# Layers 2 and 3 as one chain of 128 slots, each of two quads of heads and a few expert tiles

**Profiler page.** One profiled execution on the slowest core, in us unless ns is written; L12 is line 12 of the kernel. 1 busy time (PEld: TensorE's weight loads), 2 busy tenths in 40 slices (PEclk: granted clock), 3 DMA queues, 4 the chain that ended last, 5 costly groups with the idle time before them and its releaser, 6 DMA issues.

```text
span 3388.2 us, 40240 instructions
## 1 busy us (share of the span) xinstructions
PE 2448.5 (72%) x9792; PEld 1364.7 (40%) x9793; DVE 1620.3 (48%) x4173; ACT 1001.9 (30%) x3220; POOL 887.2 (26%) x891
## 2 busy tenths in 40 slices
PE   5888889983477678868687787866866846776462
PEld 2555555552354333433334334433433423333241
DVE  2444444442344455555445555545545545665442
ACT  2333333330112234323233342322422412332110
POOL 2555555552222311210302101031021031121313
PEclk7999999995688788888778898877977967877676
DMA  5111111301011100100100000010000010010112
GB/s 192 41 40 49 58 58 58 135 8 37 26 36 38 38 14 19 30 15 9 53 4 28 13 19 21 6 32 15 24 22 14 15 31 18 22 30 17 35 55 56
DMA packets 110910, 121.45 MB, mean 36 GB/s; under 512 B 16300, under 2 KB 83054, under 8 KB 109422
## 3 DMA queue, kind: packets, MB, share of 16 engines
q1 hardware_dynamic: 98526, 95.15, 8.5%
q0 software_dynamic: 12288, 25.19, 2.6%
HBM read 56.84 MB, written 63.44 MB: 35 GB/s over the span
## 4 chain that ended last, share of the span: by engine, by line
PE 55%; DVE 15%; issue 11%; POOL 10%; ACT 5%; DMA 1%; another core or an unknown queue 1%; DVEq 1%; SPq 0%; POOLq 0%; ACTq 0%
PE up L736 8%; PE D L651 7%; PE Y L831 7%; PE up L810 6%; PE B L632 4%; PE Y L745 3%; PE A L616 3%; POOL list L1458 3%; PE up L616 3%; PE up L820 2%; DVE xn L1019 2%; PE D L563 2%; ACT prob L906 2%; DVE nmax L1050 2%; PE up L813 2%
## 5 line engine op out<-in xcount | busy, mean ns | idle before, releaser
L1430 POOL TENSOR_TENSOR vare<-moments,eps 128x4 f32<-128x4 f32 x64 | 13.1, 205 | 1396.4 <-DVE moments L1010 1396.0
L651 PE MATMUL D<-probT,va 128*32 128x512 f32 x512 | 290.9, 662 | 60.9 <-DVE ao L1071 60.9
L563 PE MATMUL D<-const,xn 128*128 128x128 f32 x256 | 65.9, 407 | 356.8 <-DVE xn L1019 356.8
L1504 POOL TENSOR_TENSOR hid<-tg,uc 112x512 f32<-112x512 f32 x192 | 247.3, 1288 | 283.1 <-ACT uc L949 224.5
L1270 DVE SCALAR_TENSOR_TENSOR tg<-tg,up 112x512 f32<-112x512 f32 x192 | 131.7, 686 | 317.6 <-ACT tg L945 317.6
L745 PEld LDWEIGHTS Y<-wd,hid 112*128 112x128 f32 x1536 | 212.4, 202 | 124.6 <-issue 86.7
L831 PEld LDWEIGHTS Y<-wd,hid 128*128 128x128 f32 x1536 | 204.5, 206 | 143.6 <-issue 121.7
L1469 POOL DMA_INDIRECT ytmp<-list,pos_back x192 | 185.1, 964 | 292.9 <-DVE pos_back L1194 190.6
L906 ACT ACTIVATE prob<-A,nmax 128x128 f32<-128x128 f32 x512 | 181.3, 366 | 267.6 <-DVE nmax L1050 115.1
L831 PE MATMUL Y<-wd,hid 128*128 (+1 forms) x1536 | 234.5, 300 | 30.9 <-DVE x L1356 12.9
L906 ACT ACTIVATE prob<-up,nmax 128x128 f32<-128x128 f32 x512 | 181.4, 369 | 239.4 <-PE B L632 172.7
(11 more groups left out here) (174 smaller groups left out, 4375.9 us busy)
## 6 DMA issues: line engine op xcount, KB each, us to landing
list<-xn SPq DMA_DIRECT2D x21, 1536.0 KB, 9.4
uc<-list SPq DMA_DIRECT2D x240, 64.0 KB
list<-uc SPq DMA_DIRECT2D x240, 64.0 KB, 1.5
ctxT<-in_ctxT SPq DMA_DIRECT2D x32, 192.0 KB, 2.4
list<-xn,pos_now POOLq DMA_INDIRECT x192
ytmp<-list,pos_back POOLq DMA_INDIRECT x192
wg<-in_wg SPq DMA_DIRECT2D x1, 2304.0 KB, 17.5
wu<-in_wu SPq DMA_DIRECT2D x1, 2304.0 KB, 22.5
```

What stands on the lines that cost most here:

```text
L563: mm = pe.transpose(D[:, t * P:(t + 1) * P], rows[:, t, :], ident)
L651: mm = pe.matmul(D[r, :], va[:, t, r], probT[:, q % 2, :, :].rearrange("p i q -> p (i q)"), start=True, stop=True)
L1504: pool.tensor_tensor(hid[0:rows, i % HRING, :], tg[0:rows, i % 2, :], uc[0:rows, i % 2, :], ALU.mult).then_inc(hid_ready.sem, 1)
```

**Starting point.**

- time, median of 3 runs: 3384.65 us (3383.18 to 3394.57)
- the profiled execution: 3390.2 us, of which the span is 3388.2 us
- busy, share of the span: PE 72%, PEld 40%, DVE 48%, ACT 30%, POOL 26%
- mean granted clock of PE: 0.82
- DMA: 121.45 MB, mean 36 GB/s

**Computes.**

```python
x = x + _L2_xattn_ref(_layernorm(x, axis=-1), ctx_768, ctx_768, ...)   # 16 heads of 8, 128 keys a block
x = x + _L2_ffn_ref(_layernorm(x, axis=-1), ...)                       # the 2 best of 8 experts, and shared ones
x = x + _L3_xattn_ref(_layernorm(x, axis=-1), ctx_768, ...)            # 16 heads of 8
x = x + _L3_ffn_ref(_layernorm(x, axis=-1), ...)                       # the 2 best of 8 experts
```

**Patch.** Layers 2 and 3 are no longer blocks. The 16 pairs of layer and group form a chain (`CHAIN`), and each has 8 slots of two quads. In slot S the attention of one group (`now`) runs, beside the work after attention of the group behind it, the work before attention of the group ahead, and as many tile turns as `SPAN` gives to the slot. All loops are written out. The kernel after has these other changes, all in one:

- Expert weights are laid out anew in DRAM during layer 0 (`relay`), and each tile loads its expert's weights (512, 768 or 321 KB) into a ring of 5; before, they lay in SBUF.
- `tile_up` holds the weights still and streams the rows, in chunks of 128 hidden units. So the hidden rows come out transposed already; `transpose_hidden` and the copies after it are gone, and a turn has three parts.
- The probabilities are no longer multiplied by the inverse sums. The inverse sums of a block's 16 heads are spread by one product (`spread_sums`) and multiply the picked heads.
- ACT copies all transposed quads and spreads the keys (before: DVE); the second layer norm and the projections use the bank X, third of the hidden banks, which the hidden transposes have left.
- Tiles of all rounds are numbered through, so the pipeline runs empty only at the end of a segment.

```diff
-NORM2 = [7, 7, 24, 24, None]
-TURNS = {2: [0, 1, 2, 4, 5, 6, 7, 8, 9, 10, 11, 27, 28, 29, 30, 31, 32, 33],
-         3: [0, 1, 2, 5, 6, 7, 8, 9, 10, 11, 12, 13, 14, 15]}
-DEPTH = 4
+DEPTH = 3
+BEHIND = RING + DEPTH
+WRING = 5
...
+SEGMENTS = [ROUTED[0], ROUTED[1], SHARED[0], ROUTED[2], SHARED[1], ROUTED[3], ROUTED[4], ROUTED[5]]
...
+PAIRS = QUADS // 2
+CHAIN = [(K, g) for K in (2, 3) for g in range(GROUPS)]
+SPAN = {1: (-6, 24), 2: (24, 42), 3: (42, 56), 4: (57, 74), 5: (74, 88), 6: (105, 136)}
+SLOTS = range(-9, PAIRS * len(CHAIN) + PAIRS)
...
+        def slot_turns(S):
+            out = []
+            for k, (s0, s1) in SPAN.items():
+                turns = turns_of(k)
+                out += [turn for i, turn in enumerate(turns) if s0 + i * (s1 - s0) // len(turns) == S]
+            return [], out
...
+            def load_weights(n):
...
+                if r >= WRING:
+                    m = max(k for k in range(n) if ROUTED_NO[k] == r - WRING)
+                    sp.wait_ge(tile_y_read if TILES[m][0] == 3 else tile_y, m + 1)
+                sp.dma_start(w_tile[:, r % WRING, 0:WIDTH[L]], wts[L][bass.ds(e * P, P), :])\
...
+                for c in range(HIDDEN[L] // P):
+                    mm = pe.matmul(bank_g[:, c * P:(c + 1) * P], w[:, c * P:(c + 1) * P], rows, start=True, stop=True)
...
+            def slot(S):
+                now, behind, ahead, r = around(S)
+                last, _, _, rl = around(S - 1)
+                first, second = slot_turns(S)
+                if now:
+                    scores(*now, r)
+                if last:
+                    transpose_probs(*last, rl, 0)
...
+                if last:
+                    transpose_probs(*last, rl, 1)
...
+                tile_turns(second)
+                if last:
+                    weigh_values(*last, rl)
...
+                pe.wait_ge(exp_done.sem, exp_done.at(K, g, 2 * r))
...
+                if last:
+                    evacuate_probs(*last, rl, 0)
+                if now:
+                    exponentials(*now, r, 0)
...
+                if now:
+                    exponentials(*now, r, 1)
+                tile_turns(first)
+                if last:
+                    evacuate_probs(*last, rl, 1)
```

More of the change, by code:

```diff
@@ L408, in staged, with turns_of @@
[L408 to L415, removed]
-        def up_of(b, j):
-            return G if tile_layer(b, j)[0] == 2 or j % 2 == 0 else U
-        def pair(b, j):
-            return j if BLOCKS[b][2] == 2 else j - routed[b]
-        def run(first, trip, before_block, step, eng):
+        def turns_of(k):
+            a, b = FIRST[k], FIRST[k + 1]
+            inside = lambda n: n if a <= n < b else None
+            return [(inside(n - DEPTH), inside(n), inside(n - 1)) for n in range(a, b + DEPTH)]
@@ new lines, in step_slots @@
+        def step_slots(i):
+            turns = turns_of(0)[11 * i:11 * (i + 1)]
+            phases = PRE_LEN[1]
+            for p in range(phases):
+                yield [turn for k, turn in enumerate(turns) if k * phases // len(turns) == p], p
+        def slot_turns(S):
[4 more added lines that the diff above has]
+            return [], out
@@ new lines, in tile_turns, with step, slot @@
+            def tile_turns(turns):
+                for _, _, up_ in turns:
+                    if up_ is not None:
+                        tile_hidden(up_)
+            def step(g):
+                if g < STEPS:
+                    for p in range(PRE_LEN[1]):
+                        pre(1, g, p)
+                    return
+                for turns, p in step_slots(g - STEPS):
+                    pre(1, g, p)
+                    tile_turns(turns)
+            def slot(S):
+                now, behind, ahead, r = around(S)
+                last, _, _, rl = around(S - 1)
+                first, second = slot_turns(S)
+                if last:
+                    evacuate_probs(*last, rl, 0)
+                if now:
+                    exponentials(*now, r, 0)
+                if r == 3 and ahead:
+                    evacuate_norm(*ahead, LN1)
+                if r == 5 and ahead:
+                    spread_keys(*ahead)
+                if now:
+                    exponentials(*now, r, 1)
+                tile_turns(first)
+                if last:
+                    evacuate_probs(*last, rl, 1)
+                if r == 3 and behind:
+                    evacuate_norm(*behind, LN2)
+                if r == 4 and ahead:
+                    read_queries(*ahead)
+                if r == 4 and behind:
+                    exp_logits(*behind)
+                if r == 6 and ahead:
+                    read_values(*ahead)
+                tile_turns(second)
@@ L1415, in _, with end @@
+            def end():
+                turns = turns_of(7)
+                for g in range(GROUPS):
+                    tile_turns(turns[11 * g:11 * (g + 1)])
+                    recall(4, g)
+                    combine(4, g)
+            run(lambda: first_group(dve, pre), trip, step, slot, end, dve)
         @block.gpsimd
```

1146 lines of the change are left out of this document (616 added, 530 removed).

**Effect.** Faster: a run takes 13.9% less time than it did.

The changed kernel takes 2916.6 us in the median of 4 runs (2914.4 to 2920.7), against 3386.3 us (3383.2 to 3394.6): a ratio of 0.861, 95% interval 0.859 to 0.863. The forecast was 2995 us. From here on totals are medians, and stretches, slots and waits are read from one profiled execution each.

The account below looks back on a forecast made before the run. No engine is full: outside the attention, where TensorE is the bound, engines work one at a time. 895 + 210 + 45 + 1575 + 34 + 239 = 2998, forecast 2995 us; range 2850 to 3260.

Parts of the forecast that it names:

- The stages: Outside the chain: to 895 us unchanged, layer 1 210, start 45, tail 34, last round and gathers 239.
- The base slot: Two quads' attention in the chain, a closed loop through PE and ACT's second copy: mean 7.3 us, 128 slots, 934.
- the first rival: In each slot the two products with the values do not overlap: 168 us more, 3163; chance 23%.
- The sum of the chain: Layers 2 and 3: 934 + 144 + 267 at full clock, +200 for clock, 30 for gathers and tables: 1575 us.
- 9 us, x 16: Extra time each group adds to its slots, such as r = 3 +4 and r = 5 +2.5: 144 us in all.
- my sign: Expected in the changed profile: slots with three layer-2 turns take 14 to 16 us.
- The clock: Chain clock kept at the mean of 0.83, low level in 34% of the time: +200 us.
- Weights and the last round: 768 KB loads take about 3 us, hidden; in the last round SyncE's three DMAs take 3.6 us a tile.
- late loads: Each of the 152 routed turns in the chain waits 1.5 us for its load: 230 more, 3225; chance 10%.
- the starved ring: Ring starves TensorE, value products one after another, low level in 80% of time: chain 2070, time 3490; chance 12%.
- the clock did not gain: Rival for the chain: fewer long waits, low level in 10%: chain 1434, time 2854; chance 10%.
- my mark for "wrong": Prediction is wrong if slots without tile take over 11 us, or TensorE's main wait in the chain is a DMA.

Follow-up runs that it names:

- copy_on_dve: Changed kernel with the second copy of the transposed probabilities moved from ACT to DVE, behind the two maxima: 2904.9 us, ratio 0.858.
- split_wait: Changed kernel where a layer-2 tile's gate product waits only for the first gate step, the up product for the second: 2879.8 us, ratio 0.851.
- half_first: Changed kernel with half of a slot's tile turns placed between the two transposes, ahead of ACT's second copy: 2851.1 us, ratio 0.842.
- best: Changed kernel with half_first, split_wait, last-round weight loads issued by ACT, and last-round gather rows named ahead of the turns: 2786.4 us, ratio 0.821.
- serial_values: Changed kernel with both products with the values writing the same 32 rows, so they cannot overlap: 2966.6 us, ratio 0.876.
- idle_passes: Changed kernel with 16 idle TensorE passes of 128 columns in each of the 17 slots without tile: 2921.0 us, ratio 0.861.
- few_loads: Changed kernel loading weights for only the first five tiles of a round, the others using the ring's old weights: 2854.7 us, ratio 0.843.

**Why the prediction was right, point by point.**

**The stages** came out one by one: to 895 nothing; layer 1 and the start of the chain 249 (255 forecast); the tail 34 (34); the end 239 (239). Nearly all that is missing to 2998 is in the chain: 1502, not 1575.

**The base slot** is shown: 7.1 us even with a tile (7.3), 9.7 at the low clock (9.8). What it waits for is ACT's queue, as copy_on_dve shows. **The two products overlap**, so the first rival's condition did not come; its price was too high besides (50 us, not 168): I left out that more work lifts the clock, from 0.56 to 0.78 without tiles.

**The sum of the chain** was off at its two ends. By stretch, with the forecast's own terms (7.3 a slot, 1.13 for the group and, where tiles stand, 0.63 for projections without cover, then the turns; times 1.15 for the clock; 0.23 for gathers; laid out so, the rows add up to 1579):

| stretch | slots | forecast | measured |
|---|---|---|---|
| layer 1 | 24 | 271 | 237 |
| shared | 36 | 387 | 383 |
| layer 2 | 28 | 509 | 508 |
| none | 17 | 168 | 162 |
| layer 3 | 23 | 244 | 213 |

The 34 and 31 us of layers 1 and 3 are most of the 73. By group, forecast and measured: 90 each for groups 0, 1 and 2, and they took 67, 86 and 84; 74 for the seven slots of group 13, and 73; 85 each for groups 14 and 15, and 79 and 61 (to one slot after its last score). So the step that failed is "9 us, x 16", with the work without cover and the clock laid evenly on top. The chain's first group has no group behind it, and its last none ahead, so a good part of the work that these terms stand for is not there, and their clock is 0.95 and 0.94. These two make 47 of the 73 us; what in them is work and what is clock, no run separates.

In a full group the total is 2 to 7 us below the forecast, but not at the forecast's places. In groups 2 and 14 the fourth slot is 8.8 and 7.9 over the base of 7.1, and the sixth 8.5 and 6.6 (forecast 4 and 2.5); the third, fifth and seventh add next to nothing (forecast 2.5 together). The second and the eighth, for which I had no term, add 0.3 to 5.5, mostly in the waits of the last section.

The shared stretches agree by luck: 30 us of their 383 are waits that nobody forecast (last section). The layer-2 stretch agrees only in its sum, 18.2 a slot. Slots with three turns were to take 14 to 16 us by my sign and took 18.1 in the mean (10 to 23). I counted TensorE's passes, not the ring through the pair of banks (split_wait: 30 us here) nor turns queued behind copies (half_first: 42; both together 59 in best). My other charges must have been too dear by as much; one is the clock, laid at 0.83 where 0.90 and 0.87 were granted.

**The clock** of the chain is the 0.83 that I kept. But I laid its loss evenly, and it runs from 0.90 beside layer-2 tiles to 0.56 without tiles. The 75 us for a group without tiles (74.6 and 77.7) are thus right by two errors: I reckoned them at the mean clock, with extras that are too dear. The Trainium skill ("TensorE: Matmul & The Clock Gate", Part 1) has the low clock as the default that activity lifts; serial_values and idle_passes agree, from 0.56 to 0.78 and 0.91.

**Weights and the last round:** hidden, and SyncE-bound, both shown by few_loads. An issue takes 1.1 us, not 1.2: 3.3 a tile, and with the stops 146 us for 40 results, 3.7 each (3.6 forecast).

**The rivals:** late loads and the starved ring did not come; the clock did not gain. No slot without tile is over 11.7 us, and two of 17 are over 11: my mark for "wrong" was set on all of them.

**What to carry to other kernels.**

Where independent chains go through in-order queues, lay the filler work in front of the instruction that waits longest, not behind it: here the place of one turn of two or three is worth 66 us, and in the slot shown the gap also cost clock. Price the first and the last item of a pipeline apart: they have only one neighbour. Count a stretch of short work items as a ring through their banks first, and only then as busy time. And before pricing a lost overlap, ask what the busier engine's clock gives back.

**What was not expected of the hardware.**

In the shared stretches most even-numbered slots of a group take 13 to 17 us, the others mostly 7 to 8. The fourth and the sixth have their reason in TensorE's waits: there it waits for picked heads and for ACT's copies of a norm (L623) and of the keys (L760). In the second or the eighth slot ACT and DVE idle on events that lie long behind the matmul records which should have caused them; slot 31, the eighth of group 3:

```profile
1449.17 0.66 PE L715 MATMUL B<-const,prob 128*128 128x128 f32 x4
1454.17 0.69 DVE L1212 TENSOR_REDUCE nmax<-up 128x4 f32<-128x512 f32 x1 [0.70 <-remote]
1454.22 0.60 ACT L1043 ACTIVATE probT<-B 128x512 f32<-128x512 f32 x1 [6.61 <-remote]
```

The transposes' records end at 1449.83, and the copy that waits for them alone starts 4.4 us later; in the trace, their semaphore rises at 1454.20. Records of matmuls are modelled at their ends, so TensorE, or its event, came late here. A fallen clock does not explain it: the granted clock is at its full level from 1438.5 to 1452.1. The eight passes of L869 ahead end 2.87 us behind those of L865 by their semaphores (1446.99 and 1449.86), and eight passes take 2.06 at the low level (L882 above).

There are eleven such slots in the chain, the second of groups 0, 1, 2, 4 and 8 and the eighth of groups 2, 3, 4, 7, 8 and 14, and they are the eleven waits on L1043 that make 52.5 us. The same eleven are in the traces of serial_values, split_wait, half_first, idle_passes and best, so they go with a place in the program and not with a moment. What stops TensorE there is open; no run here tests it. A list of waits puts such time down to the engine in between, ACT, which was waiting too.
